# Attention products as plain fp32 matmuls on unsplit q, k, v and probabilities

## The chip, the cores and the metric

The kernel runs on one core of one Trainium2 chip. The metric is the time of one execution on the device, in microseconds (us). In a profile the engines are called PE (TensorE matmuls), PEld (TensorE weight loads), DVE (VectorE), ACT (ScalarE), POOL (GpSimd) and SP (SyncE).

## The reference, cut to what matters

Four stages follow each other on a hidden state of 1024 tokens by 256 features, each behind a layer norm and with a residual addition around it. The change is in the first one only, the sliding-window attention with 16 heads of 128 dimensions:

```python
q = (x @ Wq).reshape(1, 1024, 16, 128).transpose(0, 2, 1, 3)      # k, v alike
local = abs(q_pos - kv_pos) < 32
glob = (q_pos < 16) | (kv_pos < 16)
scores = einsum('bhqd,bhkd->bhqk', q, k) * 128 ** -0.5 + where(local | glob, 0, -inf)
out = einsum('bhqk,bhkd->bhqd', softmax(scores), v)
return out.transpose(0, 2, 1, 3).reshape(1, 1024, 2048) @ Wo
```

So each tile of 128 queries sees a window of 192 keys and 16 global keys, 208 in all, and the first 16 queries of each head see all 1024 keys. The second stage is a mixture of 16 experts (each token's top 4, computed here for all tokens), the third a recurrence, the fourth another mixture of experts with a shared one.

## The kernel before, in words

**Numbers in two parts.** A product in fp32 is made of three products of a shorter format, fp32r. Each operand is split: ScalarE writes the high part (a copy into an fp32r tile, name ending in `h`), VectorE or GpSimd the low part (source minus high part, name ending in `l`). `three` issues high x high, high x low and low x high (lines L877, L879, L878 of the helper; the trace lists every such product under these lines, so it is told apart by its tiles).

**The loop over head pairs.** `body(i, more)` runs 8 times (`PAIRS`), each pass for two heads (`head(0)`, `head(1)`) of the attention and two experts of the second stage. The engines each run their own fixed order of instructions, and semaphores tie them together. On TensorE, `head(j)` has eight steps s, one per tile of 128 queries: `scores_of(j, s)` (208 columns into `ps_s`), at s = 0 `global_scores(j)` (the global queries against all keys, two halves of 512 columns), then `expert_piece` (six matmuls of 512 columns, half of a projection of the expert), then `transposed(s - 1)` (two transposes of the probabilities into `ps_t`, L1015) and `weighted_values(j, s - 2)` (six matmuls of 128 columns into `ps_o`; the window's last 80 keys come from `vb`, a shifted copy of v that SyncE's queue makes by DMA). After the steps come the projections of the next head's q and k, with the last transposes and value sums between them. At the end of a pass there are `global_values` (nine tiles, the high and low parts of the global probabilities side by side as one block of 96 weight columns, against high and low v), `project_v` of the next pair, the expert's `down` products and the output projection `wo`.

**On VectorE**, step s is `smax` (mask and row minimum, L1458), other work of the experts (`gate`, `glu` L1502, `hidden`, `clip`), `normalise` (L1464, L1466), and `probs_lo` of the step before (L1471). At s = 7 stands `global_normalise` (L1484). After the steps come `q_lo`, `hidden_lo`, `k_lo` and, at the end of a pass, `v_lo`. **On ScalarE** a step is the exponential (L644), `probs_hi` (L679) and parts of the experts' work; then `q_hi`, `hidden_hi`, `k_hi`, `v_hi`. **GpSimd** makes the low parts of all weights (L500) and of half the hidden values (L514), and issues the weight loads.

**The waits that the change touches.** Products go through two slots of PSUM, in the order of the list `UNITS`; TensorE takes a slot when its last reader is done (`stage_free`), and for q, k and v that was VectorE's low part. `transposed(n)` waits for `p_norm` (the tile is normalised) and for `pt_lo` (VectorE has read the transposes of the tile before); `weighted_values` waits for `pt_lo` too, and for the DMA of `vb` at its first tile.

Further products run as plain fp32 already, both operands unsplit: the down bias before the loop (L967), the sum of global outputs (L1083), and `recurrence_rows` near the end (L1235, `av` against the identity, two products of 128 columns per tile).

Of the kernel before, what the change touches and what calls it, by code (L numbers as in the profile page):

```python
# [26 lines left out]
F32 = mybir.dt.float32  # L27
F32R = mybir.dt.float32r
# [34 lines left out]
BY_ACT = [u for u in UNITS if u[:2] in ("sg", "up")]  # L63
# [57 lines left out]
def build(nc, x, wq, wk, wv, wo, rw, rb, gup, gub, dnp, dnb, l1, out):  # L121
    with ExitStack() as ctx:
# [53 lines left out]
        pgT = s0("pgT", [P, VT, 2, GR], F32R)  # L176
        og = s0("og", [2 * GR, 2 * HD])
        og_sum = s0("og_sum", [2 * GR, 2, GLOBALS])
        pT = [s0(f"pT{n}", [P, 2, 2 * P], F32R) for n in "hl"]
# [102 lines left out]
        qkv_hi = sem("qkv_hi")  # L282
# [10 lines left out]
        pt_hi = sem("pt_hi")  # L293
        pt_lo = sem("pt_lo")
# [97 lines left out]
        def _(sp):  # L392
# [9 lines left out]
            with sp.Fori(0, PAIRS) as i:  # L402


                sp.wait_ge(stage_read_dve, read_dve(i - 1, "v3"))
                for n in range(2):

                    sp.dma_start(vb[n][0:WIN - P, :, :].bitcast(F32), vp[n][0:WIN - P, 1:VT, :].bitcast(F32))\
                        .then_inc(vb_ready, 16)
                    sp.dma_start(vb[n][WIN - P:KB, :, :].bitcast(F32),  # L410
                                 vp[n][HALF:HALF + GLOBALS, 0:1, :].bitcast(F32).broadcast_to([GLOBALS, NT, 2 * HD]))\
                        .then_inc(vb_ready, 16)
# [32 lines left out]
        def _(pool):  # L445
# [29 lines left out]
            for n in range(2):  # L475
                step(nc.gpsimd.affine_select(out=og_sum[:], in_=og_sum[:], compare_op=ALU.not_equal, fill=1.0,
                                             base=-GR * n, pattern=[[-HALF, 2], [-1, GLOBALS]],
                                             channel_multiplier=1))
# [89 lines left out]
        def _(act):  # L568
            for s_, per in ((qkv_hi, 8 - NEXT), (exp_done, NS), (stage_read_act, NA), (pt_hi, NP), (tanh_done, 4),
                            (h_hi, 6), (out_hi, 3), (w_hi, 4)):  # L570
                act.sem_inc(s_, per)
# [28 lines left out]
            def q_hi(i, j):  # L600
# [32 lines left out]
            for v in range(4):  # L633
                v_hi(-1, v)
# [1203 lines left out]
```

## Time and profile before

| | |
|---|---|
| time, median of 3 runs | 973.5 us (972.07 to 976.13) |
| span of the profiled execution | 975.0 us |
| mean granted TensorE clock | 0.961 of full |
| PE busy | 890.4 us, 91% |
| DVE busy | 739.2 us, 76% |
| ACT busy | 436.0 us, 45% |
| POOL busy | 258.9 us, 27% |

The profiled execution has no time beside its span; the span is the time to hold against the runs. A matmul's duration in a view is from its start to its modelled end, and successive ones overlap, so what one costs in a stream is the distance to the next one's start. The loop over the pairs runs from about 46 to 770 us of the span.

### The profile page before, as it was taken

To read this page: it belongs to the slowest core of one execution; us is meant where nothing else is said; L and a number is where in the kernel's file an instruction comes from. 1 tells how busy PE (TensorE), PEld (TensorE's weight loads), DVE (VectorE), ACT (ScalarE), POOL (GpSimd) and SP (SyncE) were. 2 spreads that over 40 slices of the span, in tenths; PEclk is the share of its full clock that TensorE was granted. 3 is DMA by queue.
4 is the path that set the end of the run, shared out by engine and by line. 5 is a ranking of instruction groups with operands and counts; after the bars stand their busy time and mean duration, and the time that the engine had idled before them with its cause. 6 is when DMAs were issued, how large, how long until landed. Compare 5 with 4: busy or idle time off the path is not lost.

```text
span 975.0 us, 17461 instructions
## 1 busy us (share of the span) xinstructions
PE 890.4 (91%) x5653; PEld 778.2 (80%) x5668; DVE 739.2 (76%) x1649; ACT 436.0 (45%) x929; POOL 258.9 (27%) x219
## 2 busy tenths in 40 slices
PE   4889899989998999899899989999998699888888
PEld 2678798879887988888798879888888677887877
DVE  4668858885888588778958885887688688777765
ACT  2345425552654356345525552654345254233331
POOL 6222403140314123223404140313110201243532
PEclk9989899989998999999999989999998989999999
DMA  4140130013101210320130012101300200113131
GB/s 148 39 88 11 66 55 32 11 65 54 43 0 65 54 43 13 81 57 11 64 54 32 11 65 54 43 0 42 77 2 1 78 11 1 45 45 89 44 89 44
DMA packets 25881, 44.49 MB, mean 46 GB/s; under 512 B 2912, under 2 KB 19696, under 8 KB 24832
## 3 DMA queue, kind: packets, MB, share of 16 engines
q1 hardware_dynamic: 19712, 23.20, 10.5%
q0 software_dynamic: 6144, 20.98, 6.3%
q8 instruction: 14, 0.23, 0.1%
q14 instruction: 11, 0.09, 0.0%
HBM read 32.63 MB, written 1.05 MB: 35 GB/s over the span
## 4 chain that ended last, share of the span: by engine, by line
PE 44%; issue 24%; DVE 18%; ACT 6%; POOL 4%; DMA 2%; DVEq 1%; ACTq 1%; SPq 0%; POOLq 0%
PE stage L877 11%; PE stage L879 10%; PE stage L878 10%; DVE pg L1484 3%; DVE ff L1502 3%; POOL edwl L559 3%; DVE sm L1458 2%; DVE pTl L1471 2%; PE ps_s L1073 2%; PE ps_o L878 2%; ACT ff L664 2%; ACT pr L644 2%; PE ps_o L879 1%; PE ps_t L1015 1%; PE ps_o L877 1%
## 5 line engine op out<-in xcount | busy, mean ns | idle before, releaser
L644 ACT ACTIVATE pr<-sm,nm 128x208 f32<-128x208 f32 x128 | 59.7, 466 | 192.6 <-DVE nm L1458 192.4
L877 PE MATMUL stage<-xTh,guwh 128*128 128x512 f32 x256 | 104.6, 409 | 3.7 <-DVE acc L1536 3.7
L500 POOL TENSOR_TENSOR guwl<-gu_raw,guwh 128x512 fp32r<-128x512 f32 x32 | 41.7, 1316 | 242.4 <-ACT guwh L585 242.3
L879 PE MATMUL stage<-xTh,guwl 128*128 128x512 f32 x256 | 101.6, 397 | 0.0
L878 PE MATMUL stage<-xTl,guwh 128*128 128x512 f32 x256 | 101.0, 395 | 0.0
L1536 DVE SCALAR_TENSOR_TENSOR acc<-stage,scores,acc 128x256 f32<-128x256 f32 x128 | 53.1, 477 | 39.6 <-PE stage L879 39.6
L514 POOL TENSOR_TENSOR hhl<-ff,hhh 128x1024 fp32r<-128x1024 f32 x16 | 38.3, 2391 | 162.7 <-ACT hhh L674 162.7
L1015 PE MATMUL ps_t<-ident,pr 128*128 128x128 f32 x256 | 50.8, 280 | 26.1 <-DVE pTl L1471 25.3
L877 PE MATMUL stage<-dnwh,hhh 128*128 128x256 f32 x256 | 74.2, 290 | 0.3
L1015 PEld LDWEIGHTS ps_t<-ident,pr 128*128 128x128 f32 x256 | 33.6, 142 | 50.5 <-DVE pTl L1471 34.1
L878 PE MATMUL stage<-dnwl,hhh 128*128 128x256 f32 x256 | 72.5, 283 | 0.0
L879 PE MATMUL stage<-dnwh,hhl 128*128 128x256 f32 x256 | 72.5, 283 | 0.0
L1502 DVE SCALAR_TENSOR_TENSOR ff<-ff 128x512 f32<-128x512 f32 x64 | 66.9, 1046 | 6.7 <-ACT ff L658 6.7
L679 ACT ACTIVATE pTh<-ps_t 128x256 fp32r<-128x256 f32 x128 | 47.2, 369 | 51.3 <-PE ps_t L1015 51.2
L500 POOL TENSOR_TENSOR qkvwl<-qkv_raw,qkvwh 128x512 fp32r<-128x512 f32 x24 | 30.8, 1288 | 122.2 <-ACT qkvwh L585 122.2
L558 POOL TENSOR_TENSOR egwl<-eg_raw,egwh 128x704 fp32r<-128x704 f32 x16 | 27.5, 1720 | 127.9 <-ACT edwh L802 83.4
L877 PEld LDWEIGHTS stage<-xTh,guwh 128*128 128x128 f32 x256 | 48.9, 191 | 13.7 <-DVE acc L1536 6.3
L1466 DVE TENSOR_SCALAR pr<-pr,rr 128x208 f32<-128x208 f32 x128 | 54.9, 429 | 4.5
L879 PEld LDWEIGHTS stage<-xTh,guwl 128*128 128x128 f32 x256 | 48.4, 189 | 11.4
L877 PE MATMUL stage<-xTh,qkvwh 128*128 128x512 f32 x128 | 56.9, 444 | 0.0
L1458 DVE CUSTOM_DVE_ANT_0 sm<-ps_s,mask 128x208 f32<-128x208 f32 x128 | 46.7, 365 | 10.3 <-PE ps_s L879 10.1
L878 PE MATMUL stage<-xTl,qkvwh 128*128 128x512 f32 x128 | 54.3, 424 | 0.0
(403 smaller groups left out, 3052.7 us busy)
## 6 DMA issues: line engine op xcount, KB each, us to landing
gu_raw<-in_L_ffn_gate_up_proj POOLq DMA_DIRECT2D x16, 512.0 KB, 3.7
dn_raw<-in_L_ffn_down_proj POOLq DMA_DIRECT2D x16, 256.0 KB, 3.7
vbh<-vph SPq DMA_DIRECT2D x8, 512.0 KB, 4.6
vbl<-vpl SPq DMA_DIRECT2D x8, 512.0 KB, 7.6
eg_raw<-in_L_ffn_w_gate SPq DMA_DIRECT2D x16, 176.0 KB
eg_raw<-in_L_ffn_w_up SPq DMA_DIRECT2D x16, 176.0 KB
ed_raw<-in_L_ffn_w_down SPq DMA_DIRECT2D x16, 176.0 KB
qkv_raw<-in_L_attn_Wq POOLq DMA_DIRECT2D x8, 256.0 KB, 2.9
```

The lines of the kernel that those rows point to most:

```text
L500: nc.gpsimd.tensor_tensor(piece[1], piece[2], piece[0].bitcast(F32), ALU.subtract).then_inc(w_lo, 1)
L514: nc.gpsimd.tensor_tensor(hh[1][:, 0], ff[:, 2], hh[0][:, 0].bitcast(F32), ALU.subtract)\
L644: nc.scalar.activation(pr[:, n % 2, 0:KW], sm[:, n % 2, :], ACT.Exp, bias=nm[:, n % 2:n % 2 + 1], scale=-1.0, accum_out=rs[:, n % 2:n % 2 ...
L679: nc.scalar.activation(pT[0][:, n % 2, :], ps_t[:, 0:2 * P], ACT.Copy).then_inc(pt_hi, 1)
L877: nc.tensor.matmul(out_, a[0], b[0], start=start, stop=False, skip_group_check=True)
L878: nc.tensor.matmul(out_, a[0], b[1], start=False, stop=False, skip_group_check=True)
L879: return nc.tensor.matmul(out_, a[1], b[0], start=False, stop=stop, skip_group_check=True)
L1015: ins = nc.tensor.transpose(ps_t[:, b * P:(b + 1) * P], pr[:, n % 2, b * P:(b + 1) * P], ident[:])
L1458: V.tensor_tensor_reduce(sm[:, n % 2, :], ps_s[:, 0:KW], mask[:, 0 if s == 0 else 2 if s == NT - 1 else 1, :], 1.0, 3e38, ALU.add, ALU.min ...
L1466: V.tensor_scalar(pr[:, n % 2, 0:KW], pr[:, n % 2, 0:KW], rr[:, n % 2:n % 2 + 1], None, ALU.mult).then_inc(p_norm, 1)
L1502: ins = V.scalar_tensor_tensor(ff[:, 1, half(h)], ff[:, 1, half(h)], 1.0, ff[:, 0, half(h)], ALU.add, ALU.mult)
L1536: ins = V.scalar_tensor_tensor(acc[:, tt, :], stage_of(f"down{q}{j}")[:, t * H:(t + 1) * H], scores[:, bass.ds(i * 2 + j, 1), tt], acc[:, ...
```

## The change

All operands of the attention products are kept once, in fp32. `qT`, `kw`, `vp`, `vb`, `pT` are no longer pairs of tiles; `pgT` has one block of 48 columns per tile instead of 96, and `og` 48 rows instead of 96. `q_lo`, `k_lo`, `v_lo`, `probs_lo` and the low part of `pgT` are gone from VectorE. ScalarE's copies stay, now into fp32 tiles, under new names (`copy_q` for `q_hi` and so on), and they alone free the staging slots of q, k and v. `pt_copied` takes the place of `pt_hi` and `pt_lo`. The `vb` DMAs are two per pass instead of four. All projections, the experts' products and the output projection keep their split form.

```diff
-BY_ACT = [u for u in UNITS if u[:2] in ("sg", "up")]
+BY_ACT = [u for u in UNITS if u[:2] in ("sg", "up") or u[0] in "qkv"]
...
-        qT = [s0(f"qT{n}", [P, HALF + T], F32R) for n in "hl"]
-        kw = [s0(f"kw{n}", [P, NT, KW], F32R) for n in "hl"]
-        vp = [s0(f"vp{n}", [P, VT, 2 * HD], F32R) for n in "hl"]
-        vb = [s0(f"vb{n}", [P, NT, 2 * HD], F32R) for n in "hl"]
+        qT = s0("qT", [P, HALF + T])
+        kw = s0("kw", [P, NT, KW])
+        vp = s0("vp", [P, VT, 2 * HD])
+        vb = s0("vb", [P, NT, 2 * HD])
...
-                sp.wait_ge(stage_read_dve, read_dve(i - 1, "v3"))
-                for n in range(2):
-
-                    sp.dma_start(vb[n][0:WIN - P, :, :].bitcast(F32), vp[n][0:WIN - P, 1:VT, :].bitcast(F32))\
-                        .then_inc(vb_ready, 16)
...
+                sp.wait_ge(stage_read_act, read_act(i - 1, "v3"))
+                sp.dma_start(vb[0:WIN - P, :, :], vp[0:WIN - P, 1:VT, :]).then_inc(vb_ready, 16)
...
-                    nc.scalar.activation(pT[0][:, n % 2, :], ps_t[:, 0:2 * P], ACT.Copy).then_inc(pt_hi, 1)
+                    nc.scalar.activation(pT[:, n % 2, :], ps_t[:, 0:2 * P], ACT.Copy).then_inc(pt_copied, 1)
...
-                    three(ps_s[:, 0:KW], [qT[m][:, HALF + s * P:HALF + (s + 1) * P] for m in range(2)],
-                          [kw[m][:, s, :] for m in range(2)], True, True).then_inc(scores_full, 1)
+                    nc.tensor.matmul(ps_s[:, 0:KW], qT[:, HALF + s * P:HALF + (s + 1) * P], kw[:, s, :],
+                                     start=True, stop=True).then_inc(scores_full, 1)
...
-                        ins = three(stage_of(u)[:, h * 512:(h + 1) * 512],
-                                    [qT[n][:, HALF * (1 - j):HALF * (1 - j) + P] for n in range(2)],
-                                    [kw[n][:, 4 * h:4 * h + 4, HALF:HALF + P] for n in range(2)], True, True)
+                        ins = nc.tensor.matmul(stage_of(u)[:, h * 512:(h + 1) * 512],
+                                               qT[:, HALF * (1 - j):HALF * (1 - j) + P],
+                                               kw[:, 4 * h:4 * h + 4, HALF:HALF + P], start=True, stop=True)
...
-                    pe.wait_ge(pt_lo, after(i, NP, n))
+                    pe.wait_ge(pt_copied, after(i, NP, n))
...
-                    three(o, [vp[m][:, t, hs] for m in range(2)], [pT[m][:, n % 2, 0:P] for m in range(2)],
-                          True, False)
-                    three(o, [vb[m][0:KB, t, hs] for m in range(2)],
-                          [pT[m][0:KB, n % 2, P:2 * P] for m in range(2)], False, True).then_inc(pv_done, 1)
+                    nc.tensor.matmul(o, vp[:, t, hs], pT[:, n % 2, 0:P], start=True, stop=False,
+                                     skip_group_check=True)
+                    nc.tensor.matmul(o, vb[0:KB, t, hs], pT[0:KB, n % 2, P:2 * P], start=False, stop=True,
+                                     skip_group_check=True).then_inc(pv_done, 1)
...
-                        for n in range(2):
-                            ins = nc.tensor.matmul(ps_s[0:2 * GR, 0:2 * HD],
-                                                   pgT[:, t].rearrange("p n g -> p (n g)"), vp[n][:, t, :],
-                                                   start=t == 0 and n == 0, stop=t == VT - 1 and n == 1,
-                                                   skip_group_check=True)
+                        ins = nc.tensor.matmul(ps_s[0:GR, 0:2 * HD], pgT[:, t], vp[:, t, :],
+                                               start=t == 0, stop=t == VT - 1, skip_group_check=True)
...
-                        if s:
-                            probs_lo(NT * j + s - 1)
...
-                    if j == 0 or more:
-                        q_lo(i, 1 - j)
```

## Rows read from the trace of the kernel before

**Rows 1.** The page, part 1: busy us, share of span, instructions.
```profile
PE 890.4 (91%) x5653; PEld 778.2 (80%) x5668; DVE 739.2 (76%) x1649; ACT 436.0 (45%) x929; POOL 258.9 (27%) x219
```

**Rows 2.** Windows: two passes (all engines), then two low-clock stretches (PE alone).
```profile
217.21:309.00 91.79, 87.67 (x563) 76.89 (x562) 70.67 (x154) 44.26 (x96) 24.24 (x20) 0.96 0.16 43
309.00:398.24 89.24, 85.09 (x563) 75.05 (x563) 69.47 (x153) 43.78 (x96) 24.24 (x20) 1.00 0.17 44
...
57.10:63.90 6.80, 5.54 (x20) 0.50 0.37 125
...
750.10:756.80 6.70, 6.70 (x35) 0.50 0.01 2
```

**Rows 3.** Waits of PE: us in total, times, longest.
```profile
PE ps_t L1015 <- DVE pTl L1471: 25.3, 16, 3.2
...
PE stage L877 <- DVE acc L1536: 3.7, 8, 0.5
```

**Rows 4.** Timeline around 297 us: start, duration, instruction, idle before.
```profile
297.21 3.49 DVE L1502 SCALAR_TENSOR_TENSOR ff<-ff 128x512 f32<-128x512 f32 x1
297.36 0.40 PE L878 MATMUL stage<-xTl,qkvwh 128*128 128x512 f32 x1
297.60 0.39 PE L879 MATMUL stage<-xTh,qkvwl 128*128 128x512 f32 x1
...
301.10 0.44 PE L1015 MATMUL ps_t<-ident,pr 128*128 128x128 f32 x2 [3.11 <-DVE pTl L1471]
```

**Rows 5.** Timeline of PE in a step: value sums, scores, then the expert.
```profile
256.19 0.31 PE L877 MATMUL ps_o<-pTh,vph 128*128 128x128 f32 x1
...
256.89 0.31 PE L877 MATMUL ps_s<-kwh,qTh 128*128 128x208 f32 x1
...
257.26 0.41 PE L877 MATMUL stage<-xTh,guwh 128*128 128x512 f32 x1
```

**Rows 6.** Timeline of PE near the end: plain products of 128 columns.
```profile
961.61 1.50 PE L1235 MATMUL stage<-ident,av 128*128 128x128 f32 x12
...
966.73 0.28 PE L879 MATMUL ps_s<-edwh,midTl 88*128 88x256 f32 x1
966.85 1.05 PE L1235 MATMUL stage<-ident,av 128*128 128x128 f32 x8
```

**Rows 7.** Timeline of PE before the loop: plain products of 256 columns.
```profile
37.86 1.13 PE L967 MATMUL ps_s<-dnb_sb,ff 16*128 16x256 f32 x4
38.82 1.02 PE L967 MATMUL ps_t<-dnb_sb,ff 16*128 16x256 f32 x4
39.78 0.39 PE L877 MATMUL stage<-qkvwh,xTh 128*128 128x256 f32 x1
```

**Rows 8.** Groups by line and form: busy us, mean ns, idle before.
```profile
L967 PE MATMUL ps_t<-dnb_sb,ff 16*128 16x256 f32 x4 | 1.0, 374 | 0.0
...
L1471 DVE TENSOR_TENSOR pTl<-ps_t,pTh 128x256 fp32r<-128x256 f32 x128 | 53.4, 417 | 1.3 <-ACT pTh L679 0.8
```

**Rows 9.** Timeline of the last pass: last tile, global values.
```profile
747.21 0.28 PE L879 MATMUL ps_o<-pTh,vbl 80*128 80x128 f32 x1
...
748.53 0.33 DVE L1466 TENSOR_SCALAR pr<-pr,rr 128x208 f32<-128x208 f32 x1
...
756.81 0.28 PE L1073 MATMUL ps_s<-vph,pgT 128*96 128x256 f32 x1
...
757.40 0.28 PE L1073 MATMUL ps_s<-vpl,pgT 128*96 128x256 f32 x1
```

**Rows 10.** Timeline of the first pass: last value tile, two waits of TensorE.
```profile
46.34 0.60 ACT L618 ACTIVATE vph<-stage 128x512 fp32r<-128x512 f32 x1 [0.76 <-PE stage L879]
...
48.15 0.50 PE L877 MATMUL stage<-kwh,qTh 128*128 128x512 f32 x1 [1.53 <-DVE vpl L1406]
...
58.35 0.47 PE L877 MATMUL ps_o<-pTh,vph 128*128 128x128 f32 x1 [3.29 <-DMA vbl<-vpl]
```

**Rows 11.** The page, part 6: DMA issues, KB each, us to landing.
```profile
vbh<-vph SPq DMA_DIRECT2D x8, 128.0 KB, 6.3
```

More of the change, by code:

```diff
@@ L175, in build @@
         pg = s0("pg", [GR, TP])
[L176 to L179, printed above, removed]
+        pgT = s0("pgT", [P, VT, GR])
+        og = s0("og", [GR, 2 * HD])
+        og_sum = s0("og_sum", [GR, 2, GLOBALS])
+        pT = s0("pT", [P, 2, 2 * P])
         oT = [s0(f"oT{n}", [P, 2, T], F32R) for n in "hl"]
@@ L474, in _ @@
             step(nc.gpsimd.memset(og_sum[:], 0.0))
-            for n in range(2):
-                step(nc.gpsimd.affine_select(out=og_sum[:], in_=og_sum[:], compare_op=ALU.not_equal, fill=1.0,
-                                             base=-GR * n, pattern=[[-HALF, 2], [-1, GLOBALS]],
-                                             channel_multiplier=1))
+            step(nc.gpsimd.affine_select(out=og_sum[:], in_=og_sum[:], compare_op=ALU.not_equal, fill=1.0,
+                                         base=0, pattern=[[-HALF, 2], [-1, GLOBALS]], channel_multiplier=1))
             step(nc.gpsimd.memset(mask[:], 0.0))
@@ L568, in _ @@
         def _(act):
-            for s_, per in ((qkv_hi, 8 - NEXT), (exp_done, NS), (stage_read_act, NA), (pt_hi, NP), (tanh_done, 4),
+            for s_, per in ((exp_done, NS), (stage_read_act, NA - NEXT), (pt_copied, NP), (tanh_done, 4),
                             (h_hi, 6), (out_hi, 3), (w_hi, 4)):
@@ L664, in up @@
                     nc.scalar.activation(ff[:, 2], stage_of(f"up{c}{j}"), ACT.Identity,
-                                         bias=up_bias(c, j), scale=0.5).then_inc(stage_read_act, 1)
+                                         bias=up_bias(c, j), scale=0.5)\
+                        .then_inc(stage_read_act, 1 + NEXT if j == 1 and c == 1 and not more else 1)
                 def hidden_hi(j, c):
@@ L1021, in weighted_values @@
                     hs = slice(j * HD, (j + 1) * HD)
-                    pe.wait_ge(pt_lo, after(i, NP, n + 1))
+                    pe.wait_ge(pt_copied, after(i, NP, n + 1))
                     if t == 0:
@@ L1055, in head @@
                     if j == 1:
-                        pe.wait_ge(pt_lo, after(i, NP, NS))
+                        pe.wait_ge(pt_copied, after(i, NP, NS))
                         pe.wait_ge(pg_ready, after(i, 2, 2))
@@ L1329, in _ @@
         def _(dve):
-            for s_, per in ((stage_read_dve, ND - NEXT - LATE), (smax_done, NS), (p_norm, NS), (recip_done, NS),
-                            (gmin_done, 2), (grecip_done, 2), (pg_ready, 2), (pt_lo, NP), (out_lo, 3), (clip_done, 4),
+            for s_, per in ((stage_read_dve, ND - LATE), (smax_done, NS), (p_norm, NS), (recip_done, NS),
+                            (gmin_done, 2), (grecip_done, 2), (pg_ready, 2), (out_lo, 3), (clip_done, 4),
                             (glu_done, 4), (h_ready, 8), (h1_lo, 4)):
@@ L1494, in gate @@
                     if 1 in halves:
-                        ins.then_inc(stage_read_dve, 1 + NEXT if j == 1 and c == 1 and not more else 1)
+                        ins.then_inc(stage_read_dve, 1)
                 def glu(j, c, halves=(0, 1)):
@@ L1588, in body @@
                 head(1)
-                if more:
-                    v_lo(i, 0)
                 dve.wait_ge(out_hi, after(i, 3, 3))
@@ L1593, in body @@
                                 oT[0][:, :, 0:GLOBALS].bitcast(F32), ALU.subtract).then_inc(out_lo, 1)
-                if more:
-                    for v in range(1, 4):
-                        v_lo(i, v)
                 down(1, 0)
```

113 lines of the change are left out of this document (40 added, 73 removed).

## The prediction

> **What bounds the kernel now.** I read the page first, for the busy shares. TensorE is busy 91% of the span, VectorE 76% [rows 1]. A TensorE that is nearly always busy sets the time, so I count first what the change does to its instruction stream and then what its gaps cost. The windows, one for each pass over a head pair, come second: passes of identical work differ by their clock. A pass with a drop to the lower level (1.2 instead of 2.4 GHz) takes 91.79 us, the pass without one 89.24 us [rows 2]. So a drop costs about 2.6 us. Third, the waits of TensorE: 25.3 us in 16 waits at the transposes of the probabilities (L1015), for VectorE's subtraction `pTl` (L1471) [rows 3]. The timeline shows one of them: VectorE starts `glu` (L1502) at 297.21, and it lasts 3.49 us; the subtraction queued behind it comes late, and TensorE, whose last record before started at 297.60 and which was due some 0.23 later, starts the transposes at 301.10, 3.11 idle [rows 4]. There are six such long waits of about 3.1 us, one for each of the first six passes, all at the last tile of the second head; the rest is a shorter one in pass seven, one in the last pass, and some 2.7 us in small ones. The clock drops follow: after five of those six long waits, after the last pass's wait, and after the wait for `vbl` in the first pass, the granted clock is 0.50 for some 6.8 us; the first and the last of these seven drops are shown [rows 2]. I found no drop in the loop over the pairs that didn't follow such a wait. The kernel is bound by TensorE's stream, plus this stall and what it does to the clock.
>
> **Prices of TensorE's products.** A split product of 128 columns costs, per record, 0.11 us (six of them from 256.19 to 256.89 are 0.70); a score of 208 columns, three records, costs 0.37 us (256.89 to 257.26) [rows 5]. The plain fp32 product stands in this trace too, at the end (`recurrence_rows`, L1235): six products are 12 records that take 1.50 us, four products are 8 records in 1.05, so (1.50 - 1.05) / 4 = 0.112 us each, and the same as a split record [rows 6]. So one plain product is two records, each as dear as one split record at 128 columns: 0.222 against 0.333 us. With 256 columns (L967) four records take 1.02 us, the last of them its full 0.374: 0.65 / 3 = 0.216 us each, 0.43 for a product [rows 7, 8]. From 128 to 256 columns the price doubles. So for 208 columns I take 0.216 x 208/256 = 0.176 a record (bounds: 0.111 and 0.216), for 512 columns 0.431 (bounds: 0.216, no dearer than 256, and twice 0.431, if it doubled again). I take the proportional value for both, since two measured widths lie on that line.
>
> The page "FP8 and Floating Point Precision" of the Trainium skill, in its TensorE Precision Notes, says that a true fp32 product takes four passes through the array, where the split form here has three; read alone it speaks against the change (a third more array work). The trace bends it: the four show up as two records, and at 128 columns two records are cheaper than three. By the rule alone the attention products would grow; that is a rival below.
>
> **The change part by part**
> 1. Value sums (`weighted_values`), 8 x 16 tiles: six records become four of 128 columns. 128 x 2 x 0.111 = -28.4 us.
> 2. Scores, 128: 0.37 becomes 2 x 0.176 = 0.352. 128 x 0.018 = -2.3 us. Bounds: -19 (0.222 each) and +8 (0.43 each).
> 3. Global scores, 16 x 2 halves of 512 columns: three records become two of 0.431. A split record of 512 columns takes 0.24 (297.36 to 297.60 [rows 4]), so 0.862 for 0.72, +0.14 a half. At the second head of a pair the next projection already waits for VectorE's `acc` (L1536), 3.7 us in 8 waits [rows 3], which covers the 0.28 us there. First heads: 8 x 2 x 0.14 = +2.3 us; without the cover +4.6.
> 4. Global values, 8 x 9: two split records of 256 columns at 0.118 (756.81 to 757.40 is five of them [rows 9]) become two of 0.216: 72 x 0.196 = +14.1 us. The high and low probabilities were stacked in one weight block before, so here there was nothing to save, and plain fp32 is simply dearer.
> 5. VectorE loses all low parts: 128 subtractions of 0.417 us, 53.4 us in all [rows 8], and those of q, k, v, `pgT`. That is off TensorE's path by itself. Its worth is the wait it ended: the transposes now wait for `p_norm` and for ScalarE's copy. In the pass shown, the normalisation of tile 7 is over when `glu` starts behind it on VectorE, near 297.21 [rows 4]; ScalarE's copy of tile 6 was long done. TensorE comes at 297.83, or up to 0.7 earlier, since three steps of 0.24 are saved between the scores that start this chain and it; VectorE's chain gets shorter by about as much, having one 0.42 us subtraction less per step. So no wait is left in passes one to seven. In the last pass there is no projection between: normalisation ends at 748.86, and the last value sum ended at 747.49 [rows 9], so 1.4 us of that wait stay. 25.3 - 1.4 = -23.9 us.
> 6. The clock. Seven drops follow seven waits, and without these I expect five in the passes and the first one to go: 6 x 2.6 = -15.6 us. The last one stays with its 1.4 us wait, by my count.
> 7. First pass. ScalarE's copy of the last value tile runs from 46.34 for 0.60 us; TensorE waited until 48.15 for VectorE behind it, and at 58.35 it had waited 3.29 us for the `vbl` transfer [rows 10]. Now SyncE issues at 46.95 two transfers instead of four. The second (128 KB) is issued 0.6 later and takes 6.3 us [rows 11]: 53.9. TensorE comes there at 55.1 - 1.0 = 54.1, plus 0.2 for the dearer global scores. So both ends meet: 58.35 - 54.0 = -4.4 us.
> 8. Last pass: the subtraction in front of the global transposes and the `pgT` one in front of the global values stood open, about 0.4 and 0.6 us: -1.0.
> 9. At no cost: ScalarE's copies keep their number and shape and write fp32; it now frees the staging of q, k and v alone. Behind its copy of k stand its copies of the outputs; before, VectorE's subtraction came after the same copy, so a wait for k can't get longer. Half of the `vb` transfers go; in later passes they are hidden behind the down and output products. The global sum with 48 rows instead of 96 has the same record count.
>
> Sum: -28.4 - 2.3 + 2.3 + 14.1 - 23.9 - 15.6 - 4.4 - 1.0 = -59.2 us. The profiled span is 975.0, so the profile after should be near 916. The span is 1.5 above the median of the runs, 973.5, from which the same sum gives 914.3.
>
> **The rivals**
> - The stall only changes hands (14%). `glu` was stretched to 3.49 us while GpSimd made low parts; the other halves of that line are far shorter. If the shifted order puts the normalisation of tile 7 where `glu` now stands, the transposes wait for `p_norm` some 2 us in seven passes, and the clock drops stay: 914.3 + 14 + 15.6 = 944. For it: VectorE is in order and the overlap is real. Against: GpSimd's work hangs on the same chain, so it shifts along.
> - The stall goes, the drops stay (10%): other small waits suffice to lower the clock. 914.3 + 15.6 = 930. Against it: all drops of this layer stand behind a long wait.
> - Every change between formats costs (5%). At L967 the first group of four plain records takes 1.13 us, the second 1.02; the way out of the second takes 0.96 (38.82 to 39.78) where four records are 0.86: 0.21 us in all [rows 7]. At about 23 stretches of plain products a pass, 184 in all, +39 us: 953. Against it: at 966.85 plain records follow the split one of 966.73 after 0.12 us and eight take 1.05, so 0.110 each from the first on [rows 6]; L967 has weights of 16 rows, which is a better reason.
> - Four full passes (4%), the case on the other side. Each plain product costs four thirds of the three split ones: value sums 0.67 to 0.89, +28; scores 0.37 to 0.49, +16; global scores +4; global values four records for two, +17. Together +65, against which only 23.9 + 15.6 + 4.4 + 1.0 = 45 are gained: 973.5 + 20 = 993. The change loses from the point where its 976 plain records cost 0.06 us more each than I count (59.2 / 976), so 0.17 at 128 columns. Against it stand the 12 records of [rows 6]. This is the result of the skill's four-pass rule taken by count.
> - More than I count (5%): scores near the price of 128 columns, or VectorE's freed time also closes the small gaps. 914.3 - 16.7 = 898.
>
> **Numbers.** The forecast has 62%, and its own range is 904 to 925. With the bound of the scores below and most of the stall that changes hands above, 896 to 943 holds eight in ten and a little more. This kernel's runs tell 0.5% from no change. Slower by more: the four passes and a remainder for what I don't see, 8%. Within 0.5%: 3%, from those two also. Faster: 89%.
>
> **What would show it right or wrong.** L1471 is gone, and no line of VectorE ends a TensorE wait of over 1 us at the transposes in passes one to seven. Value sums: two plain products, four records per tile, 0.11 apart; scores two records 0.18 apart; global values two records 0.22 apart. PEclk 1.00 in most windows of a pass; passes of about 84 us. VectorE far below its 739 us of busy time. The first value sum starts near 54 us. It would be wrong if a record of 208 columns costs over 0.25, if `p_norm` is late, or if drops stand without waits before them.

## The result, and the profile after

The kernel after takes 906.8 us (median of 4 runs, 904.8 to 910.6), the kernel before 974.7 us beside it (4 runs, 972.1 to 976.1). The ratio is 0.9309, 95% interval 0.9269 to 0.9349: 6.9% faster. The forecast was 914.3 us with a range of 896 to 943, so the time lies 7.5 us below the forecast, in the range and in the likeliest case's own (904 to 925).

The page of the kernel after, its span, part 1 and the clock of part 2, to hold against [rows 1]:

```profile
span 904.9 us, 16197 instructions
...
PE 850.8 (94%) x5237; PEld 727.0 (80%) x5252; DVE 633.2 (70%) x1398; ACT 439.4 (49%) x929; POOL 258.7 (29%) x218
...
PEclk9899999999999999999999999999999899999999
```

TensorE lost 39.6 us of busy time, of which the cheaper records are only a part, since a record at the lower clock counts as busy for longer (0.63 against 0.39 us at 512 columns in E10); the other 30.5 us of the span's 70.1 are idle time. The clock line has two of its 40 slices below nine. The low-clock stretches in the trace start at 18.5, 32.2 and 711.4 us, the first two before the loop and the third behind it. In the loop there is none.

Two passes of the kernel after in the windows view, from one group of global values to the next, beside [rows 2]:

```profile
274.75:358.00 83.25, 83.10 (x511) 71.11 (x510) 57.50 (x124) 44.67 (x95) 24.23 (x21) 1.00 0.13 39
358.00:441.21 83.21, 83.07 (x510) 71.11 (x509) 57.51 (x124) 44.68 (x95) 24.22 (x21) 1.00 0.13 39
```

Against the undisturbed pass of before (89.24, PE busy 85.09) the busy time fell by 2.0 us and the idle time from 4.15 to 0.15. In passes two to seven TensorE has no wait over 0.2 us left.

The two waits of PE that are left of [rows 3]:

```profile
PE ps_t L1009 <- DVE pr L1433: 1.4, 1, 1.4
...
PE stage L871 <- DVE acc L1498: 0.5, 3, 0.2
```

The timeline of PE in the kernel after: a full step late in the last pass, then the start of the second head of another pass, and the global values of the first pass. They answer to [rows 5] and [rows 9].

```profile
672.85 0.38 PE L1009 MATMUL ps_t<-ident,pr 128*128 128x128 f32 x2
673.07 0.39 PE L1022 MATMUL ps_o<-pT,vp 128*128 128x128 f32 x2
673.29 0.39 PE L1024 MATMUL ps_o<-pT,vb 80*128 80x128 f32 x2
673.51 0.52 PE L970 MATMUL ps_s<-kw,qT 128*128 128x208 f32 x2
...
675.26 0.38 PE L1009 MATMUL ps_t<-ident,pr 128*128 128x128 f32 x2
...
131.12 0.51 PE L970 MATMUL ps_s<-kw,qT 128*128 128x208 f32 x2
131.47 1.88 PE L978 MATMUL stage<-kw,qT 128*128 128x512 f32 x4
...
133.42 0.39 PE L872 MATMUL stage<-xTl,guwh 128*128 128x512 f32 x1
...
108.27 4.08 PE L1066 MATMUL ps_s<-vp,pgT 128*48 128x256 f32 x18
112.29 0.39 PE L871 MATMUL stage<-qkvwh,xTh 128*128 128x256 f32 x1
```

The distances give the prices. Value sums: 673.07, 673.29, 673.51, so 0.22 for a product of two records. Scores: 131.12 to 131.47, 0.35 for two records of 208 columns. Global scores: from 131.47 to 133.42, less the one split record of 0.23 between, are 1.72 us for four records: 0.43 each. Global values: 4.02 us for 18 (108.27 to 112.29), so 0.22 each. A step, from one pair of transposes to the next, lasts 2.41 us (672.85 to 675.26); before it lasted 2.61 (256.06 to 258.67).

### The profile page after: what moved, and what is told of

The parts are those of the page before. It is cut to its first block, busy times and chain, and to the rows that moved or that the text cites. A ratio compares the mean times of both kernels' runs of the same rounds, so it can differ in the third digit from the quotient of the medians.

```text
span 904.9 us, 16197 instructions
## 1 busy us (share of the span) xinstructions
PE 850.8 (94%) x5237; PEld 727.0 (80%) x5252; DVE 633.2 (70%) x1398; ACT 439.4 (49%) x929; POOL 258.7 (29%) x218
## 4 chain that ended last, share of the span: by engine, by line
PE 75%; issue 15%; POOL 5%; DVE 3%; DMA 0%; ACT 0%; DVEq 0%; POOLq 0%; SPq 0%
PE stage L871 17%; PE stage L873 17%; PE stage L872 17%; PE ps_s L970 5%; PE ps_s L1066 4%; PE ps_o L1022 3%; PE ps_o L1024 3%; PE ps_t L1009 3%; POOL edwl L552 3%; PE stage L978 2%; POOL egwl L551 2%; DVE acc L1498 1%; PE ps_t L1055 1%; PE stage L881 1%; PE stage L1216 0%
## 5 line engine op out<-in xcount | busy, mean ns | idle before, releaser
L871 PE MATMUL stage<-xTh,guwh 128*128 128x512 f32 x256 | 120.9, 472 | 1.2 <-DVE acc L1498 0.5
L970 PE MATMUL ps_s<-kw,qT 128*128 128x208 f32 x256 | 66.1, 339 | 0.0
L673 ACT ACTIVATE pT<-ps_t 128x256 f32<-128x256 f32 x128 | 48.0, 375 | 29.9 <-PE ps_t L1009 28.2
L1433 DVE TENSOR_SCALAR pr<-pr,rr 128x208 f32<-128x208 f32 x128 | 58.2, 455 | 4.5
L873 PEld LDWEIGHTS stage<-xTh,guwl 128*128 128x128 f32 x256 | 48.0, 188 | 10.9
L872 PEld LDWEIGHTS stage<-xTl,guwh 128*128 128x128 f32 x256 | 48.3, 188 | 8.1 <-issue 1.9
L871 PE MATMUL stage<-xTh,qkvwh 128*128 128x512 f32 x128 | 54.1, 422 | 0.0
L1009 PEld LDWEIGHTS ps_t<-ident,pr 128*128 128x128 f32 x256 | 35.8, 140 | 19.9 <-DVE pr L1433 1.5
```

The lines of the kernel that those rows point to most:

```text
L673: nc.scalar.activation(pT[:, n % 2, :], ps_t[:, 0:2 * P], ACT.Copy).then_inc(pt_copied, 1)
L871: nc.tensor.matmul(out_, a[0], b[0], start=start, stop=False, skip_group_check=True)
L872: nc.tensor.matmul(out_, a[0], b[1], start=False, stop=False, skip_group_check=True)
L873: return nc.tensor.matmul(out_, a[1], b[0], start=False, stop=stop, skip_group_check=True)
L970: nc.tensor.matmul(ps_s[:, 0:KW], qT[:, HALF + s * P:HALF + (s + 1) * P], kw[:, s, :], start=True, stop=True).then_inc(scores_full, 1)
L1009: ins = nc.tensor.transpose(ps_t[:, b * P:(b + 1) * P], pr[:, n % 2, b * P:(b + 1) * P], ident[:])
```

## The experiments

Each stands with what was expected of it. The kernel before took 972.2 to 975.0 us beside them (medians); passes are measured from one group of global values to the next, as in the windows above.

### E1: before, with the subtraction taken out of the queue behind `glu`

```diff
+                            if s == 7 and h == 1:
+                                probs_lo(NT * j + s - 1)
...
-                        if s:
+                        if s and s != 7:
                             probs_lo(NT * j + s - 1)
```

The first line stands ahead of `glu(j, 1, (0,))`, in both heads of a pair.

> The kernel before, all operands still split; only VectorE's order at the last tile of a head is changed: the subtraction of tile 6 stands ahead of the long glu instruction and not behind it. Theory (stall plus clock): the 3.1 us waits in the passes and the clock drops behind them end, while every TensorE record stays. 975 - 21 - 13 to 16, so 938 to 942, ratio to before near 0.965. Rival (the gain came from the cheaper products): nothing but the order of two VectorE instructions moves, so 970 to 975. Rival (stall goes, drops stay): 954.

Measured: 972.7 us, ratio 0.9982 (0.9954 to 1.0009). No gain. The waits of PE in this kernel:

```profile
PE ps_t L1061 <- DVE pTl L1471: 22.4, 8, 3.4
PE stage L877 <- DVE hhl L1522: 4.6, 8, 0.6
```

The wait left the transposes of tile 7 (L1015) and came back, 3.3 us long where it was 3.1, a few instructions later, at the transposes of the global probabilities (L1061), which wait for the subtraction of tile 7; that one was still behind `glu`. The expectation missed because it took away one link of a chain that has more. The time lies in the range of the rival "the gain came from the cheaper products", but says nothing for it: the stall that was to go was still there.

### E5: before, with the subtractions of tiles 6 and 7 ahead of `glu`

The same edit in the second head alone, with `probs_lo(NT * j + s)` put beside the first and taken from behind `clip`.

> The kernel before with all operands split; in the second head of a pair both last subtractions (tiles 6 and 7) stand ahead of the glu instructions on VectorE. E1 moved one of them and the wait went on to the other: the global transposes then waited 3.4 us for the subtraction of tile 7. Theory as mended (the stall is VectorE's glu block in front of whichever subtraction TensorE needs next, and the change removed both): waits of about 3 us end in six passes, drops with them: 938 to 946. Rival (VectorE's backlog comes out at the next consumer again, the hidden values or k): 965 to 975.

Measured: 962.7 us, 0.9885 (0.9845 to 0.9925). A miss again, between the range of the theory and that of the rival. The waits:

```profile
PE ps_s L1073 <- DVE pgT L1581: 20.9, 8, 3.0
PE ps_t L1015 <- DVE pTl L1471: 4.7, 9, 1.9
```

Now the third subtraction, that of `pgT`, is what the global values (L1073) wait for. The stall is about as long as before, so most of the 11 us come from the clock. There are five low stretches behind the waits in the passes, as before, but they last 3.4 us each here, in the kernel before 10.2 us for the first and 6.8 for the others; a full pass with one takes 90.4 us and one without 88.9, so a drop costs 1.5 us and not 2.6. And the low stretch at 57.1, behind the wait for `vbl`, is missing here though that wait is as long (3.26 us); why is not shown.

### E11: before, with all three subtractions ahead of `glu`

E5, and the subtraction of `pgT` beside the other two.

> The kernel before, with all three VectorE subtractions of the second head's end (tile 6's, tile 7's and that of the transposed global probabilities) ahead of the gated product that waits for GpSimd-slowed work; nothing else changed. Moving the first left 972.7 us and moving two left 962.7, with the wait each time at the next subtraction. Theory (the subtractions in VectorE's order are the whole stall): no wait of over 1 us at the transposes or the global values, no low-clock stretch behind them, 938 to 946 us. Rival (VectorE's work itself is late by then, and whatever is put last is waited for: the splits of q and k or the hidden values): the wait turns up at a stage buffer or the down product, some 20 us in all, and the time is 955 to 965 us.

Measured: 953.7 us (952.1 to 958.6), 0.9823 (0.9782 to 0.9864), 1.3 us short of the rival's range and well off the theory's. The waits of PE and one pass in the windows:

```profile
PE stage L877 <- DVE qTl L1392: 9.2, 7, 1.4
PE ps_t L1015 <- DVE pTl L1471: 4.4, 9, 1.9
PE stage L877 <- DVE acc L1536: 3.7, 8, 0.5
PE stage L877 <- DVE vpl L1406: 3.6, 8, 1.5
...
PE stage L877 <- DVE kwl L1399: 1.9, 7, 0.3
...
204.70:292.80 88.10, 85.20 (x563) 74.98 (x563) 67.19 (x155) 44.20 (x95) 23.79 (x21) 1.00 0.18 45
```

The clock drops behind the stall are gone from the first seven passes, and with them the difference between passes. The stall is gone only in part: idle time in a pass fell from 4.15 to 2.90 us, and most of what is left is now at the splits of q, k and v. So the order of VectorE's queue was not the whole of it. With its low parts still to make, VectorE is late somewhere, and each reordering moves the place. The change got rid of this because it takes the work out, not only the link: VectorE is busy 57.5 us in a pass after, 67.2 here.

### E2: after, with the link put back and none of the work

```diff
+                def probs_lo(n):
+                    dve.wait_ge(pt_copied, after(i, NP, n + 1))
+                    V.memset(small[:, 2:3], 0.0).then_inc(pt_lo, 1)
...
-                    pe.wait_ge(pt_copied, after(i, NP, n))
+                    pe.wait_ge(pt_lo, after(i, NS, n))
```

`probs_lo` is called where the kernel before calls it; the memset takes 0.06 us.

> The kernel after, all attention products plain; the transposes wait once more for an instruction of VectorE in the old place of the subtraction, which is now a tiny memset of one column. Theory: the link alone brings back the waits (about 3 us in six passes, 1.6 in the seventh) and the low clock behind most of them: 906.8 + 21 + 13 to 18 = 941 to 946. Rival (it was VectorE's 53 us of work that counted, not the order): 907 to 912. Rival (waits come back without drops): 928.

Measured: 945.4 us (941.6 to 949.0), 0.9681 (0.9633 to 0.973), as expected. The wait, and the first low-clock stretch behind it in the windows:

```profile
PE ps_t L1010 <- DVE small L1439: 19.9, 8, 2.8
...
106.70:110.10 3.40, 3.40 (x13) 2.36 (x11) 2.96 (x5) 1.28 (x2) 1.95 (x3) 0.50 0.10 36
```

An instruction of 0.06 us in the place of the old subtraction costs 38.6 us (945.4 less 906.8). The prediction's steps 5 and 6, stall and clock, are 39.5 together. Of the profile's difference, 36.5 us have come up by the last group of global values (723.52 against 687.04), 19.9 of them waiting. This is the direct test of them: the place in the queue is enough to bring the stall and its clock drops back, while E11 shows that leaving it is not enough without the work gone.

### E6: before, with the stall filled by matmuls that nobody reads

```diff
+                    if j == 1 and more:
+                        pe.wait_ge(smax_done, after(i, NS, NS))
+                        for _ in range(12):
+                            nc.tensor.matmul(ps_s[:], xT[0][:, 0, HALF:HALF + P],
+                                             xT[0][:, 0, HALF:HALF + 512], start=True, stop=True)
                     transposed(NT * j + NT - 1)
```

> The kernel before, plus 12 matmuls of 512 columns into a free PSUM bank ahead of the last transposes of the second head, passes one to seven; they compute nothing that is used. They take 2.8 of the 3.1 us in which TensorE stood idle. Theory (idle time there lowers the clock): the wait stays as long, the five drops in the passes go, about 13 us, less 1 us in pass seven where the wait is shorter: 961 to 964. Rival (the drops have another cause, such as the load around them): 975 to 977.

Measured: 961.4 us (956.9 to 963.0), 0.9857 (0.9815 to 0.99), as expected. A pass in the windows:

```profile
212.20:301.30 89.10, 87.60 (x575) 77.03 (x575) 70.61 (x155) 44.22 (x96) 24.27 (x20) 1.00 0.17 44
```

The passes two to six now all take 89.1 us, which before only the pass without a drop took (89.2). The time of the stall itself is still there, filled with matmuls; what is saved is the clock. So the two are separate terms, and 2.6 us a drop was right.

### E7: after, with every score product issued twice

> The kernel after with every score product issued twice, the second with the same result. If TensorE's stream alone sets the time in the steps now, and a plain product of 208 columns costs two records of 0.176 us, each of 128 costs its full 0.352: 906.8 + 45 = 952. Rival (the steps are now held by the chain through VectorE and ScalarE, and TensorE has room): 910 to 930.

Measured: 949.8 us (947.8 to 952.0), 0.9749 (0.9708 to 0.979): 43.0 more than after, for 45 counted. A pass grows from 83.2 to 88.8. Nearly every microsecond of TensorE's stream now counts in full; there is no other engine behind which it hides.

### E3: after, with q and k split again (plain values only)

`qT` and `kw` are pairs, `three` makes the scores, `q_lo` and `k_lo` stand on VectorE as before. Values, probabilities and global values are plain.

> One part of the change alone: v and the probabilities unsplit with plain value sums and global values; q and k split, scores and global scores of three products, q and k low parts on VectorE. Theory: this half holds nearly the whole gain, since scores cost the same either way: 905 to 912, ratio near 0.933. Rival (the low parts of q and k on VectorE held TensorE up too): 915 to 930.

Measured: 912.8 us (910.0 to 915.1), 0.9351 (0.9313 to 0.939). A new wait is there, and an old one is back:

```profile
PE stage L872 <- DVE hhl L1500: 6.8, 8, 0.9
PE stage L872 <- DVE acc L1514: 3.9, 8, 0.5
```

VectorE makes the low part of q ahead of the low part of the hidden values, for which the down products wait: 6.8 us. The time is 0.8 us above the theory's range and below the rival's. Nearly all of the change's gain is in the values and probabilities: 62 of 68 us. The plain scores add 6. In a pass they add 0.4 (83.65 here, 83.24 after), and that is VectorE's time, not their own price: TensorE is busy for 82.3 us of a pass here and 83.1 after, but idle for 1.36 here and 0.15 after. Over the seven passes that is 2.9 us. The rest stands behind them, where this profile has low-clock stretches from 689.2, 713.1, 805.3 and 839.4 and the kernel after one from 711.4; no run ties these to the scores.

### E4: before, with plain scores only

`qT` and `kw` are single fp32 tiles; values and probabilities stay split.

> The other part alone: q and k unsplit with plain scores and global scores; v and the probabilities split, value sums of six products, the subtraction of the probabilities in place. Theory: the stall and the drops stay, the scores are worth 0.02 us each and the global scores cost as much, so within 3 us of before: 970 to 976. Rival (plain scores and the freed VectorE are a gain of their own): 955 to 965.

Measured: 964.1 us (952.1 to 968.7, 6 runs), 0.9886 (0.985 to 0.9922), 6 us better than the theory and in the rival's range. The stall stands as before, but in the profiled run, the fastest of the six, the clock follows only one of the stalls of the passes:

```profile
PE ps_t L1016 <- DVE pTl L1458: 23.1, 15, 2.9
...
286.90:297.10 10.20, 9.25 (x34) 7.54 (x35) 6.19 (x10) 3.57 (x6) 3.13 (x4) 0.50 0.23 77
```

A wait of 2.9 us was enough for a drop in one pass and not in the next. The runs of this kernel spread over 17 us, and their mean granted clock with them: 0.987 in the fastest, 0.965 to 0.975 in the others. What is sure of the rival is 0.7 us a pass: one without a drop takes 88.5 us here and 89.2 before. The rest of the gain of plain scores without plain values is clock, and uncertain by more than its size.

### E10: after, with four transfers of the value band per pass

```diff
+                for b in (vb, vb2):
+                    sp.dma_start(b[0:WIN - P, :, :], vp[0:WIN - P, 1:VT, :]).then_inc(vb_ready, 16)
...
-                            pe.wait_ge(vb_ready, i * 32 + 32)
+                            pe.wait_ge(vb_ready, i * 64 + 64)
```

> The kernel after, with each pass's two transfers of the value band done twice, the second time into a buffer that nothing reads, and the first value sum waiting for all four, as the kernel before had four and waited for four. Nothing else changed. Theory (the fewer transfers are what let the first value sum of the first pass start without a wait, and the later passes have them early anyway): a wait of 2 to 4 us comes back once, at the first value sum of the first pass (it starts near 58 us, 55.31 in the kernel after), and the time is 909 to 913 us, 3.4 us of it only if the clock falls behind the wait. Rival (SP's queue or the DMA engines matter in every pass, so that halving the transfers gave something in each): the passes grow from 83.2 to over 83.5 us each and the time is 913 us or more. Other rival (the wait in the kernel before came from the splits behind the transfers, not from their number): no wait, 906.8 us.

Measured: 915.1 us (911.9 to 919.0), 0.9408 (0.9371 to 0.9445). The first value sum of the first pass in the timeline, a little later the clock:

```profile
56.94 0.49 PE L1024 MATMUL ps_o<-pT,vp 128*128 128x128 f32 x2 [2.92 <-DMA vb<-vp]
...
58.91 0.63 PE L873 MATMUL stage<-xTh,guwh 128*128 128x512 f32 x1
```

The wait is there once, as the theory said, and a low stretch of 3.4 us from 58.1 follows it (a record of 512 columns takes 0.63, 0.39 when the clock is up). Together they put the first global values back from 108.27 to 111.60, so by 3.3 us. So the rival of the splits is out, and the passes behind take 83.2 us each, so the rival of SyncE's queue is out as well, though the time lies in its range. The time is 2 us above the expected range; in its profile the remaining 4 us are drops in the last pass and behind the loop (689.5, 716.8, 822.7 and 839.7 against one at 711.4 in the kernel after), at places that the transfers don't touch. Whether they follow from where the loop ends or by chance is open.

### E9: after, with another order in the last pass

```diff
-                        if s == 7:
+                        if s == 7 and (j == 0 or more):
                             global_normalise(j)
...
+                        if s == 7 and j == 1 and not more:
+                            global_normalise(j)
```

The second place is behind `normalise(NT * j + s)`.

> The kernel after, with one change in the last pass alone: VectorE's division of the global rows of the second head comes behind the last tile's division, no longer ahead of it. The only wait of over 1 us that is left in the passes of the kernel after is the 1.4 us of the last transposes for that tile's division. Theory (that wait is on the path that sets the end): it goes, and the time is 1 to 1.5 us less, 905.3 to 905.8 us. Rival (the wait goes on to the global transposes, which need both divisions as well): no change, 906.8 us.

Measured: 908.4 us (906.5 to 911.8), 0.9353 (0.9322 to 0.9384): no gain. The timeline of the last pass:

```profile
682.96 0.44 PE L1009 MATMUL ps_t<-ident,pr 128*128 128x128 f32 x2 [0.38 <-DVE pr L1433]
...
684.55 0.73 PE L1055 MATMUL ps_t<-ident,pg 48*128 48x48 f32 x9 [0.71 <-DVE pg L1446]
```

The wait of 1.4 us became two, of 0.38 and 0.71; the last pass is 0.4 us shorter, too little for the runs to show. The rival was right in kind.

### E8: after, with the global values turned round

v stands as weights and the 16 probability columns of a head stream, 36 records of 16 columns instead of 18 of 256; the product that sums the global outputs (`global_columns`) isn't needed.

```diff
-                    for t in range(VT):
-                        ins = nc.tensor.matmul(ps_s[0:GR, 0:2 * HD], pgT[:, t], vp[:, t, :],
+                    for j in range(2):
+                        for t in range(VT):
+                            ins = nc.tensor.matmul(ps_s[:, j * GLOBALS:(j + 1) * GLOBALS],
+                                                   vp[:, t, j * HD:(j + 1) * HD],
+                                                   pgT[:, t, HALF * j:HALF * j + GLOBALS],
```

> The kernel after with the global values turned round: v is the weight block (128 columns), the 16 global probabilities of each head stream, 18 products of two records at 0.111, which is 4.0 us a pass against 9 of two records at 0.216, 3.9 us. The result lies as the output wants it, so the two products of the global columns (0.45 us and a wait of up to 0.7) and one copy of ScalarE go. Theory (each record pays the larger of its weights and its columns): about 0.4 us a pass less, 902 to 904. Rival (records of 16 columns cost by their columns alone, so that the turned form is far cheaper): 875 to 885. Rival (they cost more than 0.12): 908 to 912.

Measured: 915.5 us (912.7 to 918.0), 0.9398 (0.9366 to 0.9429), a miss. The timeline and the windows around the first group:

```profile
107.40 5.26 PE L1058 MATMUL ps_s<-pgT,vp 128*128 128x16 f32 x36
112.50 0.56 PE L862 MATMUL stage<-qkvwh,xTh 128*128 128x256 f32 x1
...
110.10:116.90 6.80, 6.80 (x33) 6.80 (x33) 1.83 (x3) 2.65 (x7) 0.00 (x0) 0.50 0.17 69
```

No instruction waited for anything here, and PE counts as busy for all of 6.80 us, yet the granted clock is 0.50. It fell while the row of narrow records ran, and did so in five of the first seven passes. In the last pass the low stretch starts at 690.3, ahead of the row (692.13) and behind a wait of 1.36 us, so that one says nothing of the row. The price of the records was as expected: in the sixth pass, where no drop came, the 36 take 3.94 us (531.27 to 535.21), 0.11 each, and the pass from there to the next row 81.96. What the expectation lacked was the clock.

### E12: after, turned round, with narrow and wide records taking turns

E8, and each of the 18 products stands between two of the 18 split products of the next pair's first v projection, in all passes but the last.

```diff
+                            for m, (c, d) in enumerate(((0, 0), (0, 1), (1, 0))):
+                                ins = nc.tensor.matmul(o, w[c], x[d], start=k == 0 and m == 0,
+                                                       stop=k == KC - 1 and m == 2, skip_group_check=True)
+                                if n < 2 * VT:
+                                    global_value(n)
+                                    n += 1
```

> The kernel after, with the global values computed with v as the weights and 16 probability columns streaming (36 records of about 0.112 us instead of 18 of 0.216, and no global columns), and in all passes but the last each of these 18 narrow products stands between two of the first v projection's products of the next pair instead of in one row. In one row they left 915.5 us, with a low-clock stretch of 3.4 to 6.8 us behind them in six passes. Theory (the clock falls because of the row of narrow records): mixed with records of 256 columns the drops of the passes go, that of the last pass stays, and the time is 902 to 906 us. Rival (something else in the new order lowers the clock, or narrow and wide records cost more side by side): the drops stay, or the mixed stretch takes over 8 us where the sum of its records is 6.2, 912 to 917 us.

Measured: 901.8 us (899.5 to 902.8), 0.9276 (0.9247 to 0.9306), 0.2 us better than the range expected; the fastest kernel of this study. Timeline of the first group, and a pass in the windows:

```profile
104.94 0.36 PE L1076 MATMUL stage<-qkvwh,xTh 128*128 128x256 f32 x1
105.14 0.29 PE L1055 MATMUL ps_s<-pgT,vp 128*128 128x16 f32 x2
105.28 0.36 PE L1076 MATMUL stage<-qkvwl,xTh 128*128 128x256 f32 x1
...
111.06 0.37 PE L862 MATMUL stage<-qkvwh,xTh 128*128 128x256 f32 x1
...
187.11:269.07 81.96, 81.81 (x525) 72.22 (x524) 57.52 (x124) 44.35 (x94) 24.23 (x21) 1.00 0.14 40
```

The same products in another order, and there is no drop in the passes. 18 pairs of a wide and a narrow product take 6.12 us, 0.34 each, which is one split record of 0.118 and two narrow ones of 0.112: no charge for taking turns. A pass takes 81.96 us, 1.3 less than after and as much as the pass of E8 that had no drop: the turned form gives the 1.3 us, the taking turns keeps the clock. In the last pass the products still stand in a row, and there the clock fell for 10.2 us (from 676.0, 1 us into the row, with a wait of 1.36 us shortly ahead of it). The intervals of this kernel and the kernel after overlap (up to 0.9306 and from 0.9269), but every run of it lies below every one of after, and all seven passes are shorter.

## Why the prediction was right, point by point

1. **Value sums, -28.4.** Each plain record takes 0.11 us, as read from the recurrence's products; the price held. A step as a whole got 0.20 us shorter, though, not the 0.24 of items 1 and 2 together. What was left out are the two transposes in front, which the change doesn't touch. Before, then after:

```profile
256.06 0.38 PE L1015 MATMUL ps_t<-ident,pr 128*128 128x128 f32 x2
256.19 0.31 PE L877 MATMUL ps_o<-pTh,vph 128*128 128x128 f32 x1
...
672.85 0.38 PE L1009 MATMUL ps_t<-ident,pr 128*128 128x128 f32 x2
673.07 0.39 PE L1022 MATMUL ps_o<-pT,vp 128*128 128x128 f32 x2
```

   They took 0.13 us ahead of a split record and take 0.22 ahead of a plain one. The same holds in E3 and E4, by whichever form stands behind them. The value sums themselves gained a little more than counted, 0.26 us a tile, since the six split records took 0.70 and not six times 0.111. So a product's price depends on its neighbour too, and the prediction took it for fixed.
2. **Scores, -2.3.** 0.35 a product, as interpolated between two widths (0.352). The bounds of -19 and +8 were not needed.
3. **Global scores, +2.3.** 0.43 a record at 512 columns, as extrapolated. The wait that was to cover the second head's held as well: the wait for `acc` shrank from 3.7 to 0.5 us in all.
4. **Global values, +14.1.** 0.22 a record. E8 and E12 show what was left there: turned round, the records cost the same 4 us, and a pass without a drop is 1.3 us shorter, where besides only the two products that summed the outputs, with their copy and wait, are gone.
5. **The stall, -23.9.** L1471 is gone, and the 1.4 us in the last pass stayed, to the tenth. E2 shows that the place in the queue makes it. Why VectorE is late at that place was argued and not tested: `glu` takes 3.5 us in six passes, in the kernel after as before, each time with GpSimd's subtractions beside it for over nine tenths of its length, and 0.69 us in the 50 places without them; no run moved GpSimd's work. The prediction left out what E1, E5 and E11 show: it named one wait, where behind it stood a chain of three subtractions and then a VectorE without slack. It was right because the change takes away the whole chain.
6. **The clock, -15.6.** The drops of the passes went, at 2.6 us each (E6). Wrong in one place: the last pass's drop, which "stays with its 1.4 us wait", went too, another 2.6 us. The wait is there, and in the profile of the kernel after the clock did not follow it. That is luck of the run as far as is known: behind the same wait E3 and E10 have a low stretch, at 689.2 and 689.5. The prediction also took all seven drops for 6.8 us long; the first pass's lasted 10.2 (from 115.1). In the prologue it went the other way: a low stretch from 32.2 lasts 6.8 us where before one from 33.2 lasted 3.4, and one of 3.4 us at 18.5 is new.
7. **First pass, -4.4.** TensorE starts the first value sum at 55.31, 54 predicted, 58.35 before [rows 10]: -3.0 instead of -4.4, without a wait of its own. The lower clock before the loop, just named, is why it is late: its first scores start at 47.27, 46.09 before, and in E10, with one low stretch of 3.4 us there, TensorE comes to the same place at 54.02. The second transfer lands at 53.9, as predicted, but by two errors that cancel: it is issued 1.1 us later than counted (48.68) and takes 5.2 us, not 6.3. E10 shows that two transfers instead of four are what took the wait away.
8. **Last pass, -1.0.** No such waits are left; from the global values of pass seven to those of the last it went from 84.4 to 79.4 us.
9. **No cost.** No wait for ScalarE's copies of q, k or v has come up in the passes, and the page counts 439.4 us of ScalarE for 436.0.

The sum was -59.2; the runs show -67.9 and the two profiles -70.1. Of the profiles' missing 10.9, 7.3 come up to the end of the loop, which moved by 66.5 (from 771.7 to 705.2). Passes two to seven took 499.4 us where 504 were predicted (84 each): 4.6. The last pass's drop is 2.6. Per pass that is 6.0 us won against 5.2 counted from the undisturbed pass. Idle time fell by 4.0; counted were the two waits at the transposes, 3.4, and some 0.3 of the wait for `acc` that the dearer global scores were to fill. So the idle term was 0.3 too small: VectorE had less to do, and waits too short to be listed went as well. Busy time fell by 2.0 where the products add up to 1.5 (1.79 less the 0.28 of the second head's global scores); these 0.5 us are probably no products either: in the first head of passes two to seven two steps took 2.80 and 2.95 us before, where the others took 2.62, and after none takes over 2.42, and records that start late inside such a step count as busy. This is the prediction's own rival "more than I count", at about a quarter of its size. The other 3.6 us are behind the loop, where the change touches nothing: before, the trace has four low stretches there beside the last instruction's, after it one. E9 and E10, which leave that part as it is in the kernel after, have four and three, so it looks like chance more than like the change; no run here settles it.

The rivals. The stall does not change hands in the kernel after: no wait over 0.2 us is left in passes two to seven. Drops don't outlive the stall in the passes. Changing between formats costs nothing in E12, which does it 36 times in a row; a step has two such changes after as before, so the 0.04 us that a step lacks is not their price. The four passes: the count comes out of the rows at 512 columns and not at 128. A plain product of 512 columns takes 0.86 us and one split record of 512 columns 0.23, 3.7 to 1; at 128 columns it is 0.22 to 0.11, 2 to 1. The page "FP8 and Floating Point Precision" of the Trainium skill, TensorE Precision Notes, says four passes for a true fp32 product; the trace agrees at 512 columns and differs at 128. What the narrow rows have in common is a lowest price: a plain record of 16 columns takes 0.11 us (E8), one of 128 takes 0.11, and a split record of 128 takes 0.11 too. At 128 columns three split and two plain records all pay it, and there the number of records decides.

## What to carry to other kernels

Compare forms of a product by records at their own width: at 128 columns two plain fp32 records beat three split ones (0.22 to 0.33 us), at 256 and 512 they lose (0.43 to 0.35, 0.86 to 0.70). When a wait ends on an instruction in an ordered queue, ask for the next wait behind it before you count its removal as a gain; moving an instruction moved the wait three times here, taking the work out ended it. A stall of 3 us on TensorE can cost nearly twice its length, by the clock behind it, and a filler that nobody reads buys that second part back.

## What the runs showed of the hardware that I had not expected

- The granted clock fell without any wait: in E8, behind 36 records of 16 columns in a row, with PE busy for the whole stretch, to 0.50 for 6.8 us in four passes and 3.4 in a fifth; in the other two of the first seven it stayed at 1.00. With a record of 256 columns between each two such products (E12) it stayed at 1.00 in all seven. The page "TensorE: Matmul & The Clock Gate" of the Trainium skill, Part 1, says that the clock follows how busy the array has been; in these rows it fell although the profile counts TensorE as busy throughout.
- Waits of the same length were followed by a drop in one pass and not in the next (E4; one pass of before, too), and the drops in the loop lasted 3.4, 6.8 or 10.2 us, once 13.7 (E8, last pass). A gain that consists of drops is therefore known from several runs only.
- A plain record of 16 columns costs as much as one of 128, 0.11 us, and wide split and narrow plain records take turns at no charge.
- Two plain records take 0.13 us ahead of a split record and 0.22 ahead of a plain one.
